# Layer 1 linear attention: the place of the copy of the transposed attended rows in VectorE's order

**Profile.** How to read it: one execution, slowest core, us unless ns; L and a number is a source line. 1 busy time by engine, 2 the same in 40 slices (tenths; PEclk the granted TensorE clock), 3 DMA queues, 4 the chain that set the end, 5 groups by cost and what they waited for, 6 DMA issues and landing times. The chain is left out here.

```text
span 4028.6 us, 54266 instructions
## 1 busy us (share of the span) xinstructions
PE 3272.3 (81%) x17970; PEld 2431.2 (60%) x17970; DVE 2408.0 (60%) x5510; ACT 1784.1 (44%) x3665; POOL 1964.1 (49%) x2808
## 2 busy tenths in 40 slices
PE   4630599999997669969998899999997765977798
PEld 3530355555554658858887455555556665977697
DVE  5679458888886955544444577777762385227221
ACT  2689248888887822312221333333322231432222
POOL 5538247777775544411212465555543133546443
PEclk8555699999998989969998899999998865995899
DMA  4210311111102210031411010010005302853542
GB/s 106 56 28 13 89 25 25 25 25 25 25 17 75 64 52 25 9 86 57 153 32 33 16 23 18 18 18 18 13 9 155 91 28 78 230 167 106 165 140 78
DMA packets 290996, 243.20 MB, mean 60 GB/s; under 512 B 135884, under 2 KB 252643, under 8 KB 290154
## 3 DMA queue, kind: packets, MB, share of 16 engines
q1 hardware_dynamic: 250928, 189.16, 17.3%
q10 hardware_dynamic: 26992, 26.02, 2.1%
q0 software_dynamic: 12800, 24.55, 2.1%
HBM read 157.17 MB, written 85.87 MB: 60 GB/s over the span
## 5 line engine op out<-in xcount | busy, mean ns | idle before, releaser
L741 ACT ACTIVATE l0a_junk<-l0a_ax,l0a_mid 128x768 bf16<-128x768 f32 x448 | 414.7, 927 | 108.6 <-POOL l0a_mid L401 91.6
L1460 ACT ACTIVATE l2a_prob<-l2a_ps_s 128x512 f32<-128x512 f32 x384 | 208.7, 595 | 422.5 <-PE l2a_ps_s L1336 422.5
L892 DVE TENSOR_SCALAR_CACHE_REDUCE l0a_junk<-l0a_ax,l0a_mid 128x768 bf16<-128x768 f32 x320 | 313.0, 1008 | 31.0 <-POOL l0a_mid L401 23.3
L1209 POOL TENSOR_TENSOR l2a_total<-l2a_total,l2a_prob 128x512 f32<-128x512 f32 x192 | 240.9, 1278 | 151.1 <-ACT l2a_prob L1460 151.1
L1509 DVE TENSOR_REDUCE l2a_nmax<-l2a_ps_m 128x1 fp32r<-128x512 f32 x384 | 244.0, 677 | 84.5 <-PE l2a_ps_m L1315 83.5
L859 DVE TENSOR_REDUCE l0a_nmax<-l0a_ps_m 128x2 fp32r<-128x1024 f32 x192 | 234.2, 1220 | 56.9 <-PE l0a_ps_m L541 56.9
L573 PE MATMUL l0a_ps_o<-l0a_prob,l0a_v 128*64 128x512 f32 x768 | 212.6, 633 | 39.6 <-ACT l0a_outT L729 39.6
L376 POOL TENSOR_TENSOR l0a_total<-l0a_total,l0a_prob 128x1024 f32<-128x1024 f32 x96 | 228.0, 2375 | 15.6 <-ACT l0a_prob L722 15.1
L722 ACT ACTIVATE l0a_prob<-l0a_ps_s 128x1024 f32<-128x1024 f32 x192 | 193.7, 1009 | 68.1 <-PE l0a_ps_s L562 68.1
L1209 POOL TENSOR_TENSOR l2a_total<-l2a_prob 128x512 f32<-128x512 f32 x96 | 120.8, 1279 | 185.9 <-ACT l2a_prob L1460 185.9
L1348 PE MATMUL l2a_ps_o<-l2a_prob,l2a_v 128*64 128x512 f32 x768 | 206.5, 617 | 1.3 <-DVE l2a_att L1525 1.0
(11 more groups left out here) (749 smaller groups left out, 9612.9 us busy)
## 6 DMA issues: line engine op xcount, KB each, us to landing
l3m_w<-in_L_attn_W_dram SPq DMA_DIRECT2D x24, 576.0 KB, 4.1
d_l_xs<-l1f_zeros ACTq DMA_DIRECT2D x1, 12352.0 KB, 39.5
d_l0a_att<-l0a_o SPq DMA_DIRECT2D x7, 1536.0 KB, 5.4
l3m_w<-in_L_attn_W_dram SPq DMA_DIRECT2D x24, 384.0 KB, 4.4
l3m_w<-in_L_attn_W_dram SPq DMA_DIRECT2D x48, 192.0 KB, 5.3
l4m_w<-in_L_ffn_wo_dram SPq DMA_DIRECT2D x16, 576.0 KB, 3.9
l4m_rt<-d_l_xs SPq DMA_DIRECT2D x16, 388.0 KB, 4.7
l0a_shift<-l0a_nmax SPq DMA_DIRECT2D x384, 0.5 KB, 2.0
```

Of the source, the lines that this page charges most:

```text
L741: return act.activation(junk[:, t], ax[:, b % 2, t, :], ACT.Sign, bias=mid[:, b % 2, t:t + 1], scale=-1.0, accum_out=cnt[:, b % 2, t:t + 1])
L892: return dve.tensor_scalar(junk[:, t], ax[:, b % 2, t, :], mid[:, b % 2, t:t + 1], None, ALU.is_ge, ALU.add, accum_out=cnt[:, b % 2, t:t + 1])
L1209: pool.tensor_tensor(to, pr[:, 0, :] if k == 1 else to, pr[:, k, :], ALU.add).then_inc(s_sum, 1)
L1460: act.activation(prob[:, j % 2, head, t, :], ps_s[:, head], ACT.Exp).then_inc(s_p, 1)
```

**Timings so far.**

| what | value |
|---|---|
| time, median of 3 runs | 4044.79 us (4040.0 to 4048.97) |
| profiled execution | 4030.71 us, span 4028.6 us |
| PE / DVE / ACT / POOL busy over the span | 81% / 60% / 44% / 49% |
| in this stage, 1575 to 1610 us: PE, DVE, ACT, POOL busy | 31.75, 18.02, 10.33, 15.06 of 35 us |
| in this stage, 1680 to 1715 us: PE busy, granted clock | 35.00 of 35 us, 0.90 |
| idle time of PE before L2355, released by L2540 | 17.5 us in 6 waits |
| granted clock from 1624.3 to 1627.4, 1627.4 to 1630.7, 1630.7 to 1634 us | 1.00, 0.76, 0.72 |
| granted clock from 1696 to 1699 and 1699 to 1702 us | 1.00, 1.00 |

**Task.**

```python
h = h + _L1_attn_ref(_layernorm(h, axis=-1), W_qkv, W_proj, b_proj, gamma, beta, random_features)

def _L1_attn_ref(x, ...):          # H, DH, M = 12, 16, 64
    def _phi(t, random_features):
        norm_sq = 0.5 * jnp.sum(t * t, axis=-1, keepdims=True)
        proj = jnp.einsum('bhnd,md->bhnm', t, random_features)
        return jnp.exp(proj - norm_sq) * (1.0 / math.sqrt(M))
    ...
    q_p = _phi(q, random_features)
    k_p = _phi(k, random_features)
    kv = jnp.einsum('bhnm,bhnd->bhmd', k_p, v)
    out = jnp.einsum('bhnm,bhmd->bhnd', q_p, kv)
    k_sum = jnp.sum(k_p, axis=2)
    normalizer = jnp.einsum('bhnm,bhm->bhn', q_p, k_sum)[..., None]
    out = out / (normalizer + 1e-06)
    x_attn = jnp.transpose(out, (0, 2, 1, 3)).reshape(b, n, c)
    x_attn = x_attn @ W_proj + b_proj
    y = x + x_attn
    mu = jnp.mean(y, axis=-1, keepdims=True)
    var = jnp.mean(jnp.square(y - mu), axis=-1, keepdims=True)
    return (y - mu) * jax.lax.rsqrt(var + LN_EPS) * gamma + beta
```

**Change tried.** On VectorE, in iterations 1 to 5, the statistics and the scaling of the first normalisation of batch b+2 no longer stand at the end of the iteration before; the statistics stand just ahead of `copy_aT(b - 1)`, as before, and the scaling, `first_norm`, stands between `copy_aT(b - 1)` and `add_attended(b - 1)`. No instruction is added or removed, and no other engine's order is changed.

```diff
@@ -2590,7 +2590,11 @@
                 first_norm(2)
                 for b in range(B):
                     if b >= 1:
+                        if b + 2 < B:
+                            first_statistics(b + 2)
                         copy_aT(b - 1)
+                        if b + 2 < B:
+                            first_norm(b + 2)
                         add_attended(b - 1)
                     if b + 1 < B:
                         low_qk(b + 1)
@@ -2602,9 +2606,6 @@
                     if b + 1 < B:
                         copy_v(b + 1)
                     attended(b)
-                    if b + 3 < B:
-                        first_statistics(b + 3)
-                        first_norm(b + 3)
                 copy_aT(B - 1)
                 add_attended(B - 1)
                 second_norm(B - 1)
```

**Predicted.** TensorE was taken as the limit. Five shortened waits (5 x 2.86 = 14.3 us) plus about half of the clock's part (5 x 1.62 us) made 18 us less: 4027 us, range 4017 to 4036.

**Effect.** Run time stayed within half a per cent, down by 0.39%.

The change makes the kernel 0.39% faster: 4021.45 us (median of 20 runs, 4013.73 to 4041.11) against 4040.86 us for the kernel before beside it (20 runs, 4030.18 to 4056.93). The ratio is 0.9961, 95% interval 0.9948 to 0.9974, which is 15.8 us (10.5 to 21.0). The medians lie 19.4 us apart and the means (4025.1 and 4040.5 us) 15.5 us; the ratio stands nearer to the means. In a second session the same kernel gave a ratio of 0.9952 (0.9932 to 0.9971).

A forecast was written before the change was run, and what follows sets the result against it.

The forecast's parts named there:

- the clock's part: TensorE's slow stretch from the output projection on: 1.62 us more saved in each of five iterations if full clock holds; half counted.
- TensorE as the limit of an iteration: Around the change TensorE has no long gap in an iteration except one, waiting for VectorE's copy of transposed attended rows.
- The size of the wait: Output projection starts 2.86 us sooner in five iterations, 14.3 us in all; some 0.4 us of the 3.24 us gap stays.
- The moved scalings: On VectorE, about 1.9 us fits between copy and end of the projection's first half; may delay the addition some 0.2 us.
- The strongest way to the other side: VectorE's masking comes later, TensorE waits 2 to 3 us in five iterations: 4043 to 4048 us; chance of slower 0.02.

**Why the prediction was right: the gap came off almost whole, and the clock's part was a guess.**

**The main cause.** The kernel became 15.8 us faster (ratio 0.9961, interval 0.9948 to 0.9974) because TensorE no longer idles in five iterations of the layer 1 attention while VectorE finishes a normalisation before it copies the transposed attended rows. The wait ahead of the output projection fell from 3.24 to 0.23 us, 5 x 3.01 = 15.1 us. With the new order kept and only the delay put back (2.94 us of scratch work on VectorE), the wait was 3.21 us again in four of the five iterations and the kernel took 4039.78 us, a ratio of 1.0002 (0.9987 to 1.0018) to the one before. With twice that delay the wait was 6.18 us and the ratio 1.0049 (1.0030 to 1.0067). With the order of before and the gap filled by added matmuls, so that the projection came as late as before but the clock stayed full behind it, the kernel still took 4036.9 us in the mean, 15.2 us more than the changed kernel in the same session (4021.7 us), at the same mean granted clock (0.8701 and 0.8702): the wait by itself costs that.

**TensorE sets the pace there.** The prediction took TensorE as the limit of an iteration, and this held. With the gap closed, one execution showed three iterations in a row of 30.77 us at full clock in which TensorE was busy except for 0.36 us.

**The size of the wait.** The prediction worked out that the projection would start 2.86 us sooner and that 0.4 us of the gap would stay. It starts 5.70 - 2.68 = 3.02 us sooner and 0.23 us stays: the copy begins before the last statistics instruction is recorded as ended (1589.22 against 1589.32 us), where the prediction had put it just behind. Five times 3.02 is 15.1 us against the 14.3 us forecast.

**The moved scalings cost nothing.** The prediction let them delay the addition by some 0.2 us, which TensorE would not wait for. The addition still waits 0.21 us for TensorE, so it isn't delayed; GpSimd's inverse root, for which VectorE used to wait 1.13 us, now runs under the copy. The strongest way to the other side, TensorE waiting 2 to 3 us for masked key-values, did not come: in the five iterations TensorE had no such wait. One wait of 2.1 us for the masked key-values stood in a second execution of the changed kernel, in the next iteration, and not by the new order: VectorE ended the masking 16.5 us after the start of the output projection there, as in the kernel before, where TensorE was at half clock and came later than that.

**The clock.** The prediction took half of 5 x 1.62 us, some 4 us, because half-clock stretches also occur where TensorE never idles and might just move. The reason came from a trace, but the half was a guess. The stretches behind the gaps did go: over the 5.5 us behind the start of the projection the granted clock was 0.69 in all five iterations before, and 1.00 in nine of ten in two executions of the changed kernel (3.86 us to the second matmul group in place of 5.49 us). Others came instead: in these two executions the stage held 90 and 47 us of half clock against 56 us in one of the kernel before. The whole kernel's mean granted clock is 0.8694 (20 runs) and 0.8702 (10 runs) after and 0.8688 (33 runs) before. These differences of 0.0006 and 0.0014 have standard errors of about 0.0007, and at some 3 us for each 0.001 they are worth 2 and 4 us, hardly clear of none.

At equal granted clock what is left is about the wait. At 0.871 the kernel before averages 4033.1 us (5 runs), the one with the order of before and the gap filled 4032.1 us (4 runs), and the changed one 4016.9 and 4017.9 us (5 and 4 runs), 15 to 16 us less than before. Over all levels that both have, the changed kernel takes 9 to 18 us less. An estimate from all 97 runs, a straight line in the clock with one slope for all kernels, puts it 14.6 and 15.1 us below the kernel before in the two sessions and the filled one 0.3 us below, each with a standard error of some 1.2 us.

Without regard to the clock the filled kernel had a ratio of 0.9987 (0.9968 to 1.0006), so taking away the stretches behind the gaps gives between none and 13 us, with 5 us as the middle. How much of the 15.8 us is the clock's is not settled beyond that; the wait explains all of it within the interval. That the forecast total came so near is in part luck, as the part counted for the clock was a guess and the time of a single session is only known within 5 us.

**The total.** 18 us were forecast; the ratio says 15.8 us (10.5 to 21.0) and, in the second session, 19 us (12 to 27). Of the forecast, 14.3 us were the wait, which measured 15.1 us, and some 4 us the clock.

**What to carry to other kernels.**

When one engine sets the pace, look for a gap in which it waits for another engine that is half idle, and see what that engine does just before the releasing instruction: work that is needed much later can stand behind it. Check that the moved work fits under the next wait of the same engine (here 1.6 us under the first half of a projection). One profiled execution can't show a gain of 15 us where the clock moves by as much between executions: compare the waits by trace, and the time by many runs, or at equal granted clock.

**What the runs showed of the hardware that was not expected.**

- TensorE's granted clock fell from 2.4 to 1.2 GHz in stretches in which it was busy all the time (0.69 over 20 us with PE busy 20.00 us). What lowers it there stays open.
- Two executions of the same kernel spent 90 and 47 us of the same stage at half clock, and the stage took 322.1 and 306.4 us. Over 33 runs the kernel before spread from 4024.81 to 4064.99 us, with the mean granted clock from 0.873 (4027.7 us, mean of 4 runs) down to 0.862 (4065.0 us, one run), so about 3 us for each 0.001.
- Behind each of the five gaps of 3.2 us the clock fell to 1.2 GHz (granted clock 0.69 over the next 5.5 us), within 2 us of the next matmul in the iteration at 1627 us. With the gap filled by matmuls it stayed full over those 5.5 us in all five iterations; in the one shown the fall came about 12 us after the output projection began, and lasted longer (7 in place of 3.5 us).
- Half clock can hide a wait, so waits in two traces aren't compared without the clock beside them: with the delay put back one of five gaps shrank from 3.2 to 0.82 us, where TensorE had run at half clock (0.51 from 1590 to 1594 us) ahead of it.
